# Tiles of the first layer normalization reach their transposed copy by DMA instead of TensorE

**Profile.** The page is one execution under the profiler, slowest core; times in us unless marked ns, Lnnn a source line. Parts: engine busy times, 40 slices in busy tenths (PEclk is TensorE's granted clock), DMA queues, the critical chain, the costliest instruction groups (busy, mean ns, idle before and its releaser), DMA issues.

```text
span 1141.5 us, 17236 instructions; the slowest of 8 cores (1127.9 to 1141.5 us)
## 1 busy us (share of the span) xinstructions
PE 1026.4 (90%) x5584; PEld 415.4 (36%) x5640; DVE 973.0 (85%) x935; ACT 692.3 (61%) x914; POOL 142.5 (12%) x138
## 2 busy tenths in 40 slices
PE   1999999999999898976999458999999999999996
PEld 0443333333333332321233124444444444444442
DVE  4598987777898999997758767999999999999975
ACT  3678878787888888885755633444444444444430
POOL 1101111111111111110100001111111111111110
PEclk9999999999999999995999778999999999999999
DMA  9977766666768685578679991232333333323312
GB/s 208 263 159 160 182 145 149 147 146 158 182 168 183 136 187 137 133 180 182 171 212 289 285 264 38 52 81 73 76 76 76 72 68 71 79 72 72 71 45 62
DMA packets 186775, 157.33 MB, mean 138 GB/s; under 512 B 153024, under 2 KB 157120, under 8 KB 186048
## 3 DMA queue, kind: packets, MB, share of 16 engines
q1 hardware_dynamic: 180480, 139.45, 50.3%
q0 software_dynamic: 3904, 8.39, 4.5%
q10 hardware_dynamic: 2304, 8.39, 2.0%
HBM read 97.08 MB, written 27.92 MB: 109 GB/s over the span
## 4 chain that ended last, share of the span: by engine, by line
PE 63%; DMA 12%; DVE 10%; issue 7%; SPq 4%; ACT 3%; POOL 1%; DVEq 0%; ACTq 0%; POOLq 0%
PE ps L897 13%; PE ps L908 13%; PE ps L926 12%; PE ps L778 6%; PE ps L798 5%; PE ps L831 5%; PE ps L815 3%; PE ps L767 3%; SPq L441 2%; DMA qx<-wd 2%; PE ps L805 2%; DVE qx L1181 1%; DVE qs_bm L1168 1%; DMA rb<-rscr 1%; DMA xqT<-xqb 1%
## 5 line engine op out<-in xcount | busy, mean ns | idle before, releaser
L1011 ACT ACTIVATE PT<-ps 128x1024 bf16<-128x1024 f32 (+1 forms) x320 | 280.9, 910 | 54.6 <-PE ps L805 30.9
L897 PE MATMUL ps<-wgT,xqT 128*128 128x512 bf16 (+1 forms) x768 | 173.8, 371 | 31.2 <-DMA xqT<-xqb 15.3
L908 PE MATMUL ps<-wuT,xqT 128*128 128x512 bf16 (+1 forms) x768 | 170.8, 366 | 0.0
L926 PE MATMUL ps<-wdT,hqT 128*128 128x512 bf16 x704 | 158.7, 382 | 6.3 <-DMA hqT<-hqb 6.3
L798 PE MATMUL ps<-qk 64*128 64x512 bf16 (+3 forms) x640 | 117.8, 363 | 33.4 <-ACT PT L1011 29.6
L1562 POOL TENSOR_SCALAR qs_bmc<-qs_bm 128x64 f32<-128x64 f32 (+1 forms) x68 | 74.6, 1096 | 541.2 <-DVE qs_bm L1168 541.2
L778 PE MATMUL ps<-xlT,wqk 128*128 128x512 bf16 x476 | 135.6, 383 | 4.6 <-issue 3.3
L1074 ACT ACTIVATE h_u<-ps,rstd 128x512 f32<-128x512 f32 (+1 forms) x96 | 62.3, 649 | 114.6 <-PE ps L897 114.6
L831 PE MATMUL ps<-PT,vat 128*64 128x512 bf16 (+3 forms) x640 | 122.6, 380 | 0.8 <-ACT vat L1021 0.5
L897 PEld LDWEIGHTS ps<-wgT,xqT 128*128 128x128 bf16 x768 | 76.0, 99 | 115.8 <-issue 39.2
L1078 ACT ACTIVATE h_y<-ps,rstd 128x512 f32<-128x512 f32 (+1 forms) x96 | 62.5, 651 | 79.8 <-PE ps L908 79.6
(11 more groups left out here) (89 smaller groups left out, 1274.2 us busy)
## 6 DMA issues: line engine op xcount, KB each, us to landing
qx<-wu SPq DMA_DIRECT2D x22, 512.0 KB, 4.1
qx<-wg SPq DMA_DIRECT2D x22, 512.0 KB, 4.6
x_a<-x SPq DMA_DIRECT2D x16, 512.0 KB, 15.2
qx<-wd SPq DMA_DIRECT2D x16, 512.0 KB, 4.9
x_t<-x SPq DMA_DIRECT2D x16, 512.0 KB, 8.2
xscr<-x_t ACTq DMA_DIRECT2D x16, 512.0 KB, 8.8
x_t<-xscr SPq DMA_DIRECT2D x16, 512.0 KB, 4.0
out<-x_t SPq DMA_DIRECT2D x16, 512.0 KB, 2.8
```

Of the source, the lines that this page charges most:

```text
L897: mm = te.matmul(g_bank[k][:, 0:cn], xqT[t % 2].ap()[:, kc, :], wgT.ap()[:, n0:n1, kc, :], start=(kc == 0), stop=(kc == KC - 1))
L908: mm = te.matmul(u_bank[k][:, 0:cn], xqT[t % 2].ap()[:, kc, :], wuT.ap()[:, n0:n1, kc, :], start=(kc == 0), stop=(kc == KC - 1))
L926: mm = te.matmul(psO[t % 2][:, nh * 512:(nh + 1) * 512], hqT[q % NH].ap()[:, jj, :], wdT.ap()[:, 4 * nh:4 * nh + 4, j, :], start=(j == 0), ...
L1011: c.activation(PT[n % NPT].ap()[:, :, o:512], PS[n % 2].ap().rearrange("p (h f) -> p h f", h=2)[:, :, o:512], AFT.Exp, bias=-12.0, scale=0.125
```

**Starting point.**

| what | value |
|---|---|
| time, median of 3 runs | 1145.53 us (1144.35 to 1145.86) |
| the profiled execution: its own time | 1143.06 us |
| the profiled execution: span of the slowest core | 1141.5 us |
| busy in the span: TensorE / VectorE / ScalarE | 1026.4 / 973.0 / 692.3 us |
| L942, the 128 transposes on TensorE: busy | 11.4 us |
| L1092, the 16 copies into `xlT` on ScalarE: busy, mean of one | 16.2 us, 1011 ns |
| L1100, the 16 normalizations on ScalarE: busy | 19.8 us |
| L767 (`v` units), idle of TensorE ahead of it on the load of `wv` | 6.5 us |
| x tiles (512 KB), issue to landing, median | 15.2 us |
| first weight tiles `qx<-wd` (512 KB), issue to landing, median | 4.9 us |
| TensorE's granted clock in the first 200 us | 1.00 |

**Reference program.**

```python
def _layernorm(x, axis=-1, eps=1e-5):
    m = jnp.mean(x, axis=axis, keepdims=True)
    v = jnp.var(x, axis=axis, keepdims=True)
    return (x - m) / jnp.sqrt(v + eps)

# x: (8, 2048, 1024) float32; 16 heads of 64
h = _layernorm(x)
q, k, v = h @ Wq + bq, h @ Wk + bk, h @ Wv + bv     # q, k then rotary, causal softmax
x = x + attention(q, k, v) @ Wo + bo
x = x + ffn(_layernorm(x))                          # ffn: fp4(silu(fp4(h) wg) * (fp4(h) wu)) wd

def fp4_linear(x, w):
    xq = fp4_quant_dequant(x)
    wq = fp4_quant_dequant(w)
    return jnp.einsum('bsk,nk->bsn', xq, wq)
```

**Modification.** TensorE's transposes and ScalarE's copies of the first stage are gone. SyncE issues a DMA transpose from `xl` straight into `xlT` for each tile, in its loop right behind the load of an x tile. There are six places for `xl` instead of two, each with its own semaphore: TensorE waits on it ahead of the `v` and `qk` units, and ScalarE ahead of writing the place again. The two PSUM views `PB` are no longer used.

```diff
--- before.py
+++ after.py
@@ -67,6 +67,10 @@
 XB = [i % 3 if i < 6 else (i + 1) % 4 for i in range(NW)]
 XB_N = [16 * sum(1 for j in range(i + 1) if XB[j] == XB[i])
         for i in range(NW)]
+
+
+
+NXL = 6
 
 
 def off_diag(qb, kc):
@@ -225,10 +229,11 @@
     l_xf = sems("l_xf", 4)
     l_out = sems("l_out", 4)
 
-    dve_const, dve_st, dve_mv, dve_ve, dve_ri, act_rstd1, dve_negm, act_xl, \
-        pe_xl, act_xlT = (sem(n) for n in (
+    dve_const, dve_st, dve_mv, dve_ve, dve_ri, act_rstd1, dve_negm, \
+        act_xl = (sem(n) for n in (
             "dve_const", "dve_st", "dve_mv", "dve_ve", "dve_ri", "act_rstd1",
-            "dve_negm", "act_xl", "pe_xl", "act_xlT"))
+            "dve_negm", "act_xl"))
+    l_xlT = sems("l_xlT", NXL)
 
     pe_sc, act_exp, pe_unit, act_unit, pe_block, act_o, act_den, dve_rope0a, dve_rope0, dve_ropea, \
         dve_rope, dve_dsum, dve_drcp, dve_mult = (sem(n) for n in (
@@ -261,8 +266,6 @@
     PS = [root.enter_context(nc.psum_tensor(f"ps{i}", [128, 1024], F32))
           for i in range(4)]
     UB = [PS[3].ap()[:, 0:512], PS[3].ap()[:, 512:1024]]
-    PB = [PS[2].ap()[:, 512 * i:512 * i + 512].bitcast(BF16)
-          for i in range(2)]
 
     off = [0]
 
@@ -314,7 +317,7 @@
     PT = [at(f"PT{i}", OFF_D + 40960 + 2048 * i, [128, 2, 512], BF16)
           for i in range(NPT)]
     xl1 = [at(f"xl{i}", OFF_D + 40960 + 2048 * i, [128, D], BF16)
-           for i in range(2)]
+           for i in range(NXL)]
     bvs = at("bvs", OFF_D + 55296, [1, D], BF16)
     den = [at(f"den{i}", OFF_Q + 2048 * i, [128, 512], F32)
            for i in range(3)]
@@ -468,6 +471,13 @@
                 sp.dma_start(out=x_a[t % 8][:], in_=x_v[:, t, :]
                              ).then_inc(l_x[t % 8], 16)
 
+            def xl_transpose(t):
+
+                sp.wait_ge(act_xl, t + 1)
+                sp.dma_start_transpose(
+                    out=xlT.ap()[:, :, t * 128:(t + 1) * 128],
+                    in_=xl1[t % NXL][:]).then_inc(l_xlT[t % NXL], 16)
+
             def swap0(tb):
                 sl = slice(tb * 512, (tb + 1) * 512)
                 sp.wait_ge(act_unit, UNIT_N["qk", 0, 1, tb] + 1)
@@ -617,6 +627,8 @@
             for t in range(-2, NT + 2):
                 if t + 10 < NT:
                     load_xa(t + 10)
+                if t + 2 < NT:
+                    xl_transpose(t + 2)
                 if t == 0:
                     for i in range(3):
                         w_load(i)
@@ -933,26 +945,16 @@
 
 
             te.wait_ge(l_idn, 32)
-            for t in range(NT + 2):
-                if t < NT:
-                    te.wait_ge(act_xl, t + 1)
-                    if t >= 2:
-                        te.wait_ge(act_xlT, t - 1)
-                    for j in range(KC):
-                        mm = te.transpose(PB[t % 2][:, j * 128:(j + 1) * 128],
-                                          xl1[t % 2][:, j * 128:(j + 1) * 128],
-                                          idn[:])
-                    mm.then_inc(pe_xl, 1)
-                if t >= NT:
-                    te.wait_ge(act_xlT, t - 1)
+            for t in range(2, NT + 2):
                 if t == 2:
                     te.wait_ge(l_cst, 32)
                     te.wait_ge(dve_const, 1)
-                if t >= 2:
-                    unit_mm(("v", t - 2, 0), 0, KC + 1)
+                te.wait_ge(l_xlT[(t - 2) % NXL], 16 * ((t - 2) // NXL + 1))
+                unit_mm(("v", t - 2, 0), 0, KC + 1)
                 if t >= 4 and t % 4 < 2:
                     if t % 4 == 0:
-                        te.wait_ge(act_xlT, t)
+                        for k in (t - 2, t - 1):
+                            te.wait_ge(l_xlT[k % NXL], 16 * (k // NXL + 1))
                     unit_mm(("qk", 0, t % 4, t // 4 - 1), 0, KC)
 
             for n in range(NS * NP + 2):
@@ -1087,17 +1089,12 @@
                     c.wait_ge(l_bqk, 16)
                 if 5 <= t and (t - 1) % 4 < 2:
                     unit_evict(("qk", 0, (t - 1) % 4, (t - 1) // 4 - 1))
-                if 0 <= t < NT:
-                    c.wait_ge(pe_xl, t + 1)
-                    c.copy(xlT.ap()[:, :, t * 128:(t + 1) * 128],
-                           PB[t % 2].rearrange("p (j f) -> p j f", f=128)
-                           ).then_inc(act_xlT, 1)
                 if 0 <= t + 2 < NT:
                     k = t + 2
                     c.wait_ge(dve_negm, k // 2 + 1)
-                    if k >= 2:
-                        c.wait_ge(pe_xl, k - 1)
-                    c.activation(xl1[k % 2][:], x_a[k % 8][:], AFT.Identity,
+                    if k >= NXL:
+                        c.wait_ge(l_xlT[k % NXL], 16 * (k // NXL))
+                    c.activation(xl1[k % NXL][:], x_a[k % 8][:], AFT.Identity,
                                  bias=negm1.ap()[:, k:k + 1],
                                  scale=rstd1.ap()[:, k:k + 1]
                                  ).then_inc(act_xl, 1)
```

**Effect.** Slower: a run takes 1.4% more time than it did.

The kernel takes 1160.92 us (median) against 1145.69 us before. The ratio is 1.0145 with a 95% interval of 1.0124 to 1.0166, so the change makes it 16.6 us slower (0.0145 x 1145.69).

A forecast was written before the change was run, and what follows sets the result against it. VectorE's chain, started by the first weight loads, was taken to bound the first stage. From 1145.5 us, plus 5 for three transposes, plus 1 for the other 13, minus 1.5 saved: 1150 us, 1138 to 1158 in 8 of 10 cases.

The forecast's parts named there:

- VectorE, not TensorE, sets the first stage: First stage: the chain of waits runs mostly through VectorE until 114.43 us, though TensorE looks full.
- the forecast of 0 to 2 us: First stage: of 11.4 us TensorE and 16.2 us ScalarE work removed, only 0 to 2 us counted as gain.
- the transposes stand ahead of the weight loads that start VectorE's chain: SyncE's order: transposes of tiles 0, 1 and 2 precede the first weight loads; estimated cost 5 us.
- 2.5 to 9 us: Bounds on the cost of three transposes ahead of the first weight loads: 0.8 us each at 309 GB/s, 3.0 us landing.
- SyncE's issue time, 1.43 us for a transpose, has room: SyncE in the first stage: issuing a transpose takes 1.43 us and fits; no cost counted for it.
- 1 us for the other 13 transposes: Later transposes meet a DMA share of 0.75 and lengthen later weight loads a little: 1 us in all.
- the sum: Forecast time: 1145.5 + 5 + 1 - 1.5 = 1150 us.
- The way to the other side: Strongest rival: TensorE sets the first stage's length and its 11.4 us come off whole, 1134 us; no separate chance given.

The follow-up runs named there:

- the last control: Kernel before with x loads, tables, first three swaps and weight loads 3 to 6 issued by ScalarE, no extra transposes: 1160.48 us, 1.0136.

**Why the prediction had the direction and not the size.**

**What costs the time.** The main cause of the 16.6 us is shown: it is the 16 DMA transposes themselves, in a stretch in which the DMA engines are already nearly full. Put into the kernel before as pure extras, with TensorE's transposes kept and nothing using what they deliver, they cost 1.68%, 19 us, no less than the change; 16 plain copies of the same size in the same places cost 0.35%, 4 us. They act in two ways that the traces show. They hold SyncE: on core 0 the first one for 12.87 us, all 16 together for 49.5 us of issuing, with the x tiles, the weight loads and the swaps behind them in its order. And they take the engines from other queues: where ScalarE issued the swaps of 64 KB, one took up to 18.86 us with the extra transposes on SyncE, against 9.7 at the most without them. How much of the 16.6 us belongs to each way stays open. With the x loads, the tables and the first swaps taken out of SyncE's order the extra transposes cost 14.7 us, and with four weight loads taken out too 12.4; but the intervals (15 to 23 us for the 19, 9 to 20, 4 to 21) overlap, the last control was itself 1.36% slower than before, and no run left nothing behind the transposes.

**Borne out, as far as the runs go: VectorE, not TensorE, sets the first stage, and the saved work buys next to nothing.** 11.4 us of TensorE and 16.2 us of ScalarE were taken away, and the stage got 16.7 us longer. The change as a whole (1.0145, 1.0124 to 1.0166) and the extra transposes without any saving (1.0168, 1.0131 to 1.0204) cannot be told apart: the difference is 2.6 us, between -2 and 7. It holds the saving less what TensorE's new wait costs. No run measured the saving by itself; the forecast of 0 to 2 us is in keeping with this, and a saving of 11.4 us would need a wait that eats most of it again.

**Right in kind: the transposes stand ahead of the weight loads that start VectorE's chain.** The prediction put the cost there, and the first weight load left at 38.26 us instead of 23.15.

**Wrong: their size.** The step that failed is the estimate that three transposes ahead of the weight loads cost "2.5 to 9 us", 5 in the middle. The load left 15.1 us later. The upper bound came from a transpose that lands in 3.0 us in a quiet queue, times three. In the full stretch the first one took 18.5 us to land, and it held SyncE for 12.87 us, which a landing time taken elsewhere doesn't tell.

**Wrong: "SyncE's issue time, 1.43 us for a transpose, has room".** That figure came from a transpose at 97 us, with fewer loads under way. The issue took 1.23 us at the least, 2.0 in the median and 12.87 at the most. This is the mistake behind the other one: the issue of a transpose was taken to have a fixed price, and it is held while its own queue still has loads to move, which takes long when the engines are full. When the x loads were issued by ScalarE, the first transpose found SyncE's queue empty and was issued in 1.48 us with the engines full; the second, behind it, was held for 20.0 us.

**Wrong: 1 us for the other 13 transposes.** Those of tiles 9 to 11 held SyncE for 10.5 us, with the weight load behind them leaving at 77.14 us. A swap landed in 11.07 us, and VectorE waited 7.6 us for swaps instead of 2.4. With the first three weight loads put ahead of all transposes, so that the main delay in the sum was gone, the kernel still took 1156.1 us (1.0127, 1.0098 to 1.0156), and its chain of waits went through a transposed tile that landed after 21.25 us and a swap that took 10.53. So the failed step is also one of the path: the sum had one, through the weight loads, and there were others nearly as long, through the transposed tiles and the swaps.

**The way to the other side did not come.** A stage set by TensorE would have given 1134 us; TensorE now stands idle until 37.0 us for the first transposed tile, where its first matmul of V started at 30.5 us before.

The Trainium skill's page "DMA: Bandwidth & Descriptors", section "Rules for kernel authors", says that spreading DMAs over SyncE, ScalarE and GpSimd gives no bandwidth, since all run on the same 16 engines. The runs agree: with the x loads moved to ScalarE the kernel with the change took 1167.85 us, no less than the 1160.92 us with them on SyncE. The same section advises the hardware transpose for transposing in a DMA. That concerns how to do it in a DMA, of which no run here tried another way; here the choice was against TensorE, which had 11.4 us of such work and room for it.

**What to carry to other kernels.**

A DMA transpose is not a copy of the same size: here it is 1056 small packets against 144. Its issue was held, for 12.87 us at first, while loads that stood ahead of it in its own queue had yet to move through full DMA engines, and everything behind it in the issuer's order was held too. So price it from the DMA share of the stretch into which it goes and from what its queue still has under way, not from its landing time in a quiet stretch, and look at what stands behind it in its queue. Before moving work off an engine, see in the chain of waits whether that engine sets the stretch: TensorE was 90% busy from 60 to 70 us, and yet no gain from taking 11.4 us of work off it could be measured.

**What the runs showed of the hardware that was not expected.**

- The issue of a DMA transpose took from 1.23 to 20.0 us. With nothing left to move in its own queue it took 1.48 to 2.16 us on the eight cores, although the engines were full (share 1.02 on core 0); directly behind another transpose it took 20.0 us in the same run. A plain copy took 0.56 us at a moment when the transpose took 12.57, and plain loads were held too, for up to 3.17 us on core 0, with ten DMAs of their queue not yet landed.
- Sixteen extra transposes (4.2 MB) raised the DMA share from 60 to 80 us to 1.16 at 171 GB/s; the same bytes as plain copies ran at 0.95 and 227 GB/s.
- TensorE's granted clock was 0.73 of full speed from 50 to 60 us after the change, a mix of its two levels of 1.2 and 2.4 GHz, behind a stretch in which TensorE was busy 2.97 and 5.77 of 10 us; before the change it was 1.00 there. The eight matmuls at 51.09 us took 3.57 us, eight of the same form at 57.15 us 1.85 us. That is 1.7 us on the chain of core 0, right behind a wait of 5.3 us for a transposed tile.
